# Transposing q and k on TensorE with ScalarE copies, and writing out the loop over batches

### What does this kernel compute?

```python
q, k, v = (split(q), split(k), split(v))            # x @ Wq, x @ Wkv
q = _head_rmsnorm(q, q_gamma)
k = _head_rmsnorm(k, k_gamma)
sim = jnp.einsum('bhid,bhjd->bhij', q, k)
sim = jnp.tanh(sim / SOFTCLAMP) * SOFTCLAMP
sim = sim * DIM_HEAD ** (-0.5)
attn = jax.nn.softmax(sim, axis=-1)
out = jnp.einsum('bhij,bhjd->bhid', attn, v)
out = out.transpose(0, 2, 1, 3).reshape(b, n, HEADS * DIM_HEAD)
return out @ Wo
# block:
h = _layernorm(x, axis=-1) * (1 + ca) + sa
x = x + ga * _L0_attn_ref(h, ...)
h = _layernorm(x, axis=-1) * (1 + cb) + sb
x = x + gb * _L0_ffn_ref(h, ...)
```

### What was edited?

The transposing DMA is gone. In each slot TensorE transposes the eight 128x128 blocks of the tile 5 slots ahead into `T16`, a float16 view of bank `M6`, and one ScalarE copy of 128x1024 elements brings them to `QK`, whose layout changes. The projections and the transposes take turns in the bank. The loop over batches 2 to 5 is written out. The lead-in batch projects q and k into `M7` instead of `M6`.

```diff
-        QK = sb("QK", [P, 2, 2, GH, SEQ], F16)
+        QK = sb("QK", [P, 2, RING, SEQ], F16)
+        T16 = M6[:, :].bitcast(F16).rearrange("p (h t) -> p h t", t=P)
-            return (M6, ACC) if isinstance(b, int) and b < 0 else (M6, M6)
+            return (M7, ACC) if isinstance(b, int) and b < 0 else (M6, M6)
...
-            for b in (-1, 0, 1):
-                for h in range(HEADS):
-                    slot(b, h)
-            if segment:
-                segment(2)
-            with eng.Fori(2, NB - 2) as b:
-                for h in range(HEADS):
-                    slot(b, h)
-            if segment:
-                segment(NB - 2)
-            for b in (NB - 2, NB - 1):
+            for b in range(-1, NB):
                 for h in range(HEADS):
                     slot(b, h)
...
# SyncE
-                        for i in range(2):
-                            hold(sp, t_dma[i], 16 * (PAIRS * b + (h + 6) // 2))
-                        sp.dma_start(KS[DH:P, hs, :], QK[0:DH, g % 2, 1]).then_inc(k_swap[g], 16)
-                        sp.dma_start(KS[0:DH, hs, :], QK[DH:P, g % 2, 1]).then_inc(k_swap[g], 16)
-                    if live(b, h, 6):
-
-                        g, t, s = (h + 6) % HEADS // GH, (h + 6) % NT, HEADS * b + h
-                        hold(sp, qlo_rdy, s + 7)
-                        if t == 0 and live(b, h, -2):
-                            hold(sp, s_ps, 2 * (s + 2))
-                        sp.dma_start_transpose(QK[:, g % 2, :, :, t * P:(t + 1) * P].rearrange("p r h t -> p (r h) t"),
-                                               qks[:, (h + 6) % 2].rearrange("p n a d -> p (n a d)")
-                                               ).then_inc(t_dma[(h + 6) % 2], 16)
+                        sp.wait_ge(t_ev, HEADS * b + h + 6)
+                        sp.dma_start(KS[DH:P, hs, :], QK[0:DH, 1, hs, :]).then_inc(k_swap[g], 16)
+                        sp.dma_start(KS[0:DH, hs, :], QK[DH:P, 1, hs, :]).then_inc(k_swap[g], 16)
...
# GpSimd, ahead of the write of qks
-                            hold(pool, t_dma[(h + 7) % 2], 16 * (PAIRS * b + (h + 7) // 2))
+                            hold(pool, t_ps, s + 5 + 1)
...
# ScalarE, ahead of the second half's exponential
+                    if live(b, h, 5):
+
+                        g, t = (h + 5) % HEADS // GH, (h + 5) % NT
+                        act.wait_ge(t_ps, s + 5 + 1)
+                        nc.scalar.activation(QK[:, :, GH * (g % 2):GH * (g % 2) + GH, t * P:(t + 1) * P],
+                                             T16.rearrange("p (r h) t -> p r h t", r=2), ACT.Copy).then_inc(t_ev, 1)
                     exponential(b, h, 1)
...
# TensorE, near the start of the slot
+                    if live(b, h, 5):
+
+                        pe.wait_ge(qlo_rdy, s + 5 + 1)
+                        if live(b, h, 7) and not first(b, 0):
+                            pe.wait_ge(v_evac, s + 8)
+                        elif live(b, h, 4):
+                            pe.wait_ge(t_ev, s + 5)
+                        for n in range(2 * GH):
+                            last = nc.tensor.transpose(T16[:, n, :],
+                                                       qks[:, (h + 5) % 2, n].rearrange("p a d -> p (a d)"),
+                                                       ident16[:])
+                        last.then_inc(t_ps, 1)
...
# TensorE, ahead of the projection of q and k
+                        elif live(b, h, 5):
+                            pe.wait_ge(t_ev, s + 5 + 1)
```

More of the change, by code:

```diff
@@ L62 @@
 FFN0 = 7
-VEC_STEPS = 142
+VEC_STEPS = 86
 MAGIC = 1597463007.0
@@ L313, in block_kernel @@
         qk_ps, v_ps = sem("qk_ps"), sem("v_ps")
+        t_ps = sem("t_ps")
         s_ps = sem("s_ps")
@@ L328, in block_kernel @@
         v_ev = sem("v_ev")
-        t_dma = [sem(f"t_dma{i}") for i in range(2)]
+        t_ev = sem("t_ev")
         tanh_d = sem("tanh_d")
@@ L659, in scores @@
                         ks = slice((2 * u + a) * P, (2 * u + a + 1) * P)
-                        mm(S[u][:, a, :], QK[:, r // GH, 1, r % GH, ks], QK[:, r // GH, 0, r % GH, :], start=True, stop=False)
-                        last = mm(S[u][:, a, :], KS[:, r, ks], QK[:, r // GH, 0, r % GH, :], start=False, stop=True)
+                        mm(S[u][:, a, :], QK[:, 1, r, ks], QK[:, 0, r, :], start=True, stop=False)
+                        last = mm(S[u][:, a, :], KS[:, r, ks], QK[:, 0, r, :], start=False, stop=True)
                     last.then_inc(s_ps, 1)
@@ L692, in slot @@
                         pe.wait_ge(xh_rdy, NT * (b + 2))
+                        if isinstance(b, int) and b == 0:
+                            pe.wait_ge(sqa_d, 12)
                         if live(b, h, -3):
@@ L723, in slot @@
                                 pe.wait_ge(sqa_d, s + 12)
+                        elif live(b, h, 5):
+                            pe.wait_ge(t_ev, s + 5 + 1)
                         elif live(b, h, 7):
                             pe.wait_ge(v_evac, s + 8)
-                        if isinstance(b, int) and s == 0:
-                            pe.wait_ge(sqa_d, s + 12)
                         elif live(b, h, 11):
@@ L749, in slot @@
                                 pe.wait_ge(sqa_d, s + 13)
-                        elif live(b, h, 7):
-                            pe.wait_ge(v_evac, s + 8)
+                        elif live(b, h, 5):
+                            pe.wait_ge(t_ev, s + 6)
                         mm3(proj_banks(b)[1][:, 0:GW], part(hV, slice(i * P, (i + 1) * P)),
```

### Where does the old version spend its time?

One profiled execution on the slowest core, in us unless ns is written; L12 is line 12 of the kernel. 1 busy time (PEld: TensorE's weight loads), 2 busy tenths in 40 slices (PEclk: granted clock), 3 DMA queues, 4 the chain that ended last, 5 costly groups with the idle time before them and its releaser, 6 DMA issues. The chain is left out here.

```text
span 1298.6 us, 27518 instructions
## 1 busy us (share of the span) xinstructions
PE 989.4 (76%) x9638; PEld 686.0 (53%) x9638; DVE 920.0 (71%) x2029; ACT 767.2 (59%) x1140; POOL 1026.3 (79%) x774
## 2 busy tenths in 40 slices
PE   2456676888887887878868787868888788878867
PEld 2235454556655565555645565555655566545544
DVE  4756666688768876678766877488776877687646
ACT  1357766666657665576656666476565766575611
POOL 2588999899889998799787999789988998984200
PEclk9998988889988998989889899899998899989989
DMA  4023331222232221322122322222213222222000
GB/s 181 16 58 69 56 56 36 55 50 43 49 66 49 42 50 27 74 42 50 41 43 50 50 50 46 61 51 42 50 27 65 42 50 50 59 49 42 1 17 8
DMA packets 154821, 63.75 MB, mean 49 GB/s; under 512 B 137280, under 2 KB 149568, under 8 KB 154560
## 3 DMA queue, kind: packets, MB, share of 16 engines
q1 hardware_dynamic: 154688, 61.98, 24.1%
HBM read 9.52 MB, written 2.10 MB: 9 GB/s over the span
## 5 line engine op out<-in xcount | busy, mean ns | idle before, releaser
L1073 DVE TENSOR_TENSOR pl<-pr,ph 128x2048 f16<-128x2048 f32 x128 | 341.4, 2667 | 11.4 <-POOL ph L460 11.4
L460 POOL TENSOR_SCALAR ph<-pr 128x2048 f16<-128x2048 f32 x128 | 245.3, 1916 | 102.6 <-ACT pr L511 102.5
L511 ACT ACTIVATE pr<-pr 128x1024 f32<-128x1024 f32 x256 | 262.8, 1056 | 0.0
L502 ACT ACTIVATE pr<-S 128x1024 f32<-128x1024 f32 x256 | 260.9, 1022 | 2.5 <-DVE pl L1073 2.0
L677 PE MATMUL O<-Vh,ph 128*128 128x65 f16 x2048 | 220.9, 202 | 8.5 <-DVE O_sb L1086 8.3
L660 PE MATMUL S<-QK 128*128 128x512 f16 x512 | 211.1, 412 | 12.0 <-issue 10.2
L678 PE MATMUL O<-Vl,ph 128*128 128x64 f16 x2048 | 219.8, 200 | 0.0
L679 PE MATMUL O<-Vh,pl 128*128 128x65 f16 x2048 | 219.5, 201 | 0.0
L661 PE MATMUL S<-QK,KS 128*128 128x512 f16 x512 | 207.6, 405 | 0.0
L677 PEld LDWEIGHTS O<-Vh,ph 128*128 128x128 f16 x2048 | 199.1, 103 | 13.5 <-DVE pl L1073 6.9
L678 PEld LDWEIGHTS O<-Vl,ph 128*128 128x128 f16 x2048 | 199.2, 103 | 4.6 <-issue 1.6
(11 more groups left out here) (201 smaller groups left out, 2029.5 us busy)
## 6 DMA issues: line engine op xcount, KB each, us to landing
KS<-QK SPq DMA_DIRECT2D x64, 256.0 KB, 3.6
x_in<-in_x SPq DMA_DIRECT2D x8, 256.0 KB, 3.1
QK<-qks SPq DMA_TRANSPOSE x128, 3.1
x<-in_x SPq DMA_DIRECT2D x8, 256.0 KB, 3.3
out<-hb SPq DMA_DIRECT2D x8, 256.0 KB, 2.7
pr<-in_wqkv SPq DMA_DIRECT2D x1, 1536.0 KB, 7.1
OT<-in_wg SPq DMA_DIRECT2D x1, 576.0 KB, 10.9
OT<-in_wu SPq DMA_DIRECT2D x1, 576.0 KB, 11.8
```

The source lines that it names most:

```text
L460: nc.gpsimd.tensor_scalar(ph[:, h % 2].rearrange("p a q -> p (a q)"), pr[:, h % 2].rearrange("p a q -> p (a q)"), 1.0, 0.0, ALU.mult, ALU. ...
L502: nc.scalar.activation(pr[:, k, 2 * u:2 * u + 2, :], S[u][:], ACT.Tanh, scale=QSCALE * QSCALE / SOFTCLAMP).then_inc(tanh_d, 1)
L511: nc.scalar.activation(half, half, ACT.Exp, scale=SOFTCLAMP * DH ** -0.5).then_inc(exp_d, 1)
L1073: V.tensor_tensor(pl[:, h % 2], pr[:, h % 2], ph[:, h % 2], ALU.subtract).then_inc(plo_rdy, 1)
```

### What were the times without the change?

| what | value |
|---|---|
| median of 3 runs | 1301.73 us (1301.62 to 1305.87) |
| profiled execution: its own time, span | 1300.37 us, 1298.6 us |
| GpSimd (POOL) busy | 1026.3 us, 79% |
| TensorE (PE) busy | 989.4 us, 76% |
| VectorE (DVE) busy | 920.0 us, 71% |
| ScalarE (ACT) busy | 767.2 us, 59% |
| hardware DMA queue, share of 16 engines | 24.1% |
| mean granted TensorE clock | 0.919 of full speed |

### Did it help?

New time over old: 1.0029, so close to no change.

The kernel after took 1306.43 us (median of 20 runs, 1303.13 to 1311.0), the kernel before 1302.78 us in the same session (20 runs, 1301.14 to 1306.79). The ratio is 1.0029, with a 95% interval of 1.0019 to 1.0040: slower by 0.3%, some 4 us. The profiled execution after has a span of 1304.8 us (before 1298.6 us).

What follows compares the result with a forecast made beforehand. GpSimd was taken to set the pace where the change acts. The sum was 1302 - 17 (loop) + 29 (copy), less a few: 1310 us, with a range of 1278 to 1345.

Steps and rivals of the forecast that it cites:

- within 0.5%: Whole kernel: time after within 0.5% of the time before; chance 0.14.
- slower by over 0.5%: Whole kernel: time after more than 0.5% above the time before; chance 0.50.
- The DMA's removal gives nothing by itself: Transposing DMA's queue: nobody on the path waits for it, so freeing it gives nothing by itself.
- The written-out loop gives 17 us: GpSimd's pause before the first split of q and k: 0.27 us for each of 64 slots, 17 us less.
- The copy lies on the path where GpSimd already waits: 28 x 1.02 us = 29 us more: ScalarE's copy between a head's two exponentials: adds 1.02 us at 28 GpSimd waits, 29 us more.
- the 37 waits: GpSimd's waits for ScalarE's exponentials before the change, 102.5 us; some nine at the very end, where nothing is transposed.
- TensorE's 0.8 us should mostly fall into idle time: Eight TensorE transposes a slot, about 0.10 us weight load each: some 0.8 us, mostly in idle time.
- the shared bank has no time of its own: Bank shared by transposes and projections: makes the order tighter, but given no time of its own.

### Why was the prediction right in its outcome and in part wrong in its reasons?

**The main cause.** Two effects nearly cancel. Writing out the loop alone, with the transposing DMA kept, made the kernel 1.3% faster (1286.57 us, ratio 0.9871). Transposes and copy on the engines cost 1.6% on top of that (0.9871 to 1.0029, some 21 us). In the profiles the two kernels with the loop written out, one with the DMA and one with the transposes on TensorE, differ by 19.4 us, and 12.4 us of that lies in one place: from GpSimd's rounding step of head 1 to that of head 4 in batches 1 to 6, where TensorE also runs the output projection.

How the 21 us divide is less certain. Cutting the copy to a thirty-second gave back 0.7%, 9 us. Seven of the eight transposes gave back another 0.35%, some 5 us, by ratios to the kernel before, and 9.4 us by plain times. Against straight code with the DMA this leaves 7 us by ratios and 1.5 us by plain times, and some 2 us of either is a memory write that the runs with a cut copy had at their start. Nor was the share of TensorE's clock isolated: with the same program, the stretch from head 1 to head 4 took 31.21 us in a batch whose slot of head 1 had a mean granted clock of 0.94 of full speed, and 33.92 us in one with 0.69. At a like clock in both kernels it took 34.00 us with the transposes on TensorE and 32.12 us with the DMA.

**The outcome.** The prediction said 1310 us, slightly slower, and 1306.43 us is near it. But +0.3% lies within 0.5%, to which it gave a chance of 0.14, and not in slower by over 0.5%, its favourite with 0.50.

**"The DMA's removal gives nothing by itself."** Right, as far as the runs can show it. The transposing DMA left the queue (24.1% to 8.0% of the engines' span), and the straight kernel that kept it was the fastest measured.

**"The written-out loop gives 17 us."** Right in size (16.9 us), wrong in place. It was reckoned as 0.27 us of GpSimd pause in each of 64 slots. The pauses did go, but in the profiles 11.7 of 13.2 us came from the first two slots of three batches, where TensorE and VectorE had stood still for 3.4 us and 2.7 us without a wait that the profile shows, once at each return of the loop. The looped batch with pauses but no return ahead of it took 147.3 us, written out 148.4 us. The agreement of the total is luck.

**"The copy lies on the path where GpSimd already waits: 28 x 1.02 us = 29 us more."** Right in kind. GpSimd's wait for the exponentials rose from 102.5 us to 135.5 us, while it stayed at 101.8 us with the loop written out and the DMA kept. It was not spread over 28 waits, though: 22.8 of the 33.0 us came at one step a batch, that of head 2. Too large in size: the copy's own time was worth 9 to 11 us, not 29. ScalarE's waits for TensorE ahead of its copy of the projected q and k, 130.5 us in the straight kernel with the DMA, were down to 57.6 us, so much of the copy probably fell into that time. The count was off as well: in the trace after, the last copy stands in the slot of head 10 of the last batch, and only five of the 37 waits lie behind that slot, not nine. The same rule then gives 33 us. ScalarE works in program order: an exponential whose input was ready stood from 683.11 to 687.06 us behind the copy, which itself waited 3.03 us. The Trainium skill (TensorE: Matmul & The Clock Gate, Architectural detail: the array is 16× 32×32, not 1× 128×128) calls ScalarE's queue a strict first-in-first-out one, and the trace agrees.

**"TensorE's 0.8 us should mostly fall into idle time", and "the shared bank has no time of its own".** This step failed. The eight transposes take 0.6 us a slot in the trace, and taking seven of them out gave back 5 to 9 us; and TensorE's projection waited 31.8 us in 52 places for the copy to leave the bank, 91.8 us when the copy was put behind the exponential, a kernel that took 1325.68 us. By luck, too much for the copy and too little for TensorE made up a sum of the right size.

**A cause that looked sure and was not.** The largest single new wait is ScalarE's 3 us ahead of the copy in the third slot of each batch, for transposes behind an output projection of 4.3 us. With the transposes put ahead of the projection that wait vanished, and the kernel stayed as slow (ratio 1.0071): the next interval grew by what the first had lost, since TensorE's sequence in that slot set the later step either way (ScalarE's next copy of projected q and k came 17.48 us after the rounding step of head 1 before the move, and 17.57 us after it).

The Trainium skill (VectorE: DVE Perf Modes, Rules for kernel authors) advises TensorE for a 128x128 transpose where PSUM is an acceptable destination, and the DMA otherwise. By the time of one operation the trace agrees: eight blocks in 0.6 us on TensorE, 3.1 us from issue to landing by DMA. For this kernel it does not: the DMA's 3.1 us were on nobody's path, TensorE's and ScalarE's time was, and with the DMA the straight kernel took 1286.57 us, with TensorE 1306.43 us. The measurement decides.

### What carries over to other kernels?

Split a change of two parts and run each alone: a net of 0.3% hid a gain of 1.3% and a loss of 1.6%, and the half that gains can be had by itself. Price work that moves from a quiet queue to busy engines on every engine and every shared bank that it passes, also where that engine has idle time on average. The longest new wait is not yet the cause: remove it and see whether the end of the stretch moves.

### What did the runs show of the hardware?

- At each return of the hardware loop TensorE stood for 3.3 to 3.5 us and VectorE for 2.6 to 2.9 us with no wait that the profile shows, in three returns out of three; at the same places of straight code neither did. Six packets of the instruction queues fell into the 12 us around each return, one into the same time of straight code.
- Inside the loop GpSimd paused 0.29 to 0.37 us between two dependent steps where its waits compare with a register and bump a semaphore; in straight code it is 0.09 us. In the one looped batch without a return ahead of it these pauses cost no time (147.3 us against 148.4 us).
- With the transposing DMA gone, which had held the DMA engines for 16% of the span, ScalarE's 128x1024 tanh took 1024 ns, and 1022 ns before.
- Eight more transposes a slot on TensorE, for which nothing else waits, raised its mean granted clock from 0.918 to 0.943 in the profiles. Low clock on the path costs: the same 48 products with the values took 1.63 us in a slot at a mean clock of 0.94 of full speed and 2.85 us in one at 0.69.
